# Seventeen attention heads turned by PE instead of by a DMA copy and DVE, and a new order of group 0

**Profiler page.** How to read it: one execution, slowest core, us unless ns; L and a number is a source line. 1 busy time by engine, 2 the same in 40 slices (tenths; PEclk the granted TensorE clock), 3 DMA queues, 4 the chain that set the end, 5 groups by cost and what they waited for, 6 DMA issues and landing times.

```text
span 700.4 us, 10616 instructions
## 1 busy us (share of the span) xinstructions
PE 591.9 (85%) x3771; PEld 511.1 (73%) x3771; DVE 570.1 (81%) x874; ACT 388.7 (55%) x834; POOL 343.7 (49%) x310
## 2 busy tenths in 40 slices
PE   8899999999999938839899885756999894778897
PEld 4698898888888927728788775646778783776584
DVE  3659999999999949977999987894999995845763
ACT  3766566667655528544558544753566752623471
POOL 2211114423423486963373686967265549663543
PEclk9999999999999978969999996996999997779899
DMA  9505223353523582512822284441262248010843
GB/s 200 175 12 138 64 61 81 73 121 68 136 60 70 167 232 61 155 31 61 244 62 61 61 292 111 116 99 31 60 185 61 62 134 270 1 65 0 312 190 128
DMA packets 51740, 78.95 MB, mean 113 GB/s; under 512 B 5220, under 2 KB 44008, under 8 KB 47592
## 3 DMA queue, kind: packets, MB, share of 16 engines
q1 hardware_dynamic: 46504, 43.28, 27.1%
q0 software_dynamic: 4608, 34.74, 14.4%
q10 hardware_dynamic: 576, 0.26, 0.1%
HBM read 47.59 MB, written 0.26 MB: 68 GB/s over the span
## 4 chain that ended last, share of the span: by engine, by line
PE 33%; DVE 32%; POOL 15%; issue 10%; ACT 7%; DMA 3%; DVEq 0%; POOLq 0%; ACTq 0%
PE ps_av L572 14%; PE ps_s L572 11%; DVE chunk_max L1599 10%; DVE pt_lo L1326 5%; DVE leaf L1588 5%; POOL leaf L1753 5%; DVE pt_lo L445 4%; PE ps_ring L850 4%; PE ps_m L572 3%; ACT prob L1233 3%; POOL leaf L1757 2%; DMA w_room<-down_k_dram,idx 2%; POOL leaf L1776 2%; ACT pt_hi L1158 2%; POOL pt_lo L445 2%
## 5 line engine op out<-in xcount | busy, mean ns | idle before, releaser
L1233 ACT ACTIVATE prob<-ps_s,neg_max 128x1024 f32<-128x1024 f32 x128 | 141.6, 1112 | 123.3 <-DVE neg_max L1684 123.2
L572 PE MATMUL ps_av<-pt_hi,c_hi 128*128 128x256 f32 x512 | 156.6, 306 | 59.1 <-DVE x_sb L1630 31.8
L1599 DVE TENSOR_REDUCE chunk_max<-ps_s 128x1 f32<-128x1024 f32 x128 | 150.9, 1218 | 2.8 <-PE ps_s L572 2.7
L572 PE MATMUL ps_av<-pt_lo,c_hi 128*128 128x256 f32 x512 | 151.1, 295 | 0.0
L572 PE MATMUL ps_av<-pt_hi,c_lo 128*128 128x256 f32 x512 | 151.0, 295 | 0.0
L572 PEld LDWEIGHTS ps_av<-pt_hi,c_hi 128*128 128x128 f32 x512 | 104.7, 204 | 63.5 <-issue 60.4
L572 PE MATMUL ps_s<-ct_hi,q_hi 128*128 128x512 f32 x256 | 113.5, 443 | 7.3 <-POOL ct_lo L1722 4.3
L1326 DVE TENSOR_TENSOR pt_lo<-ps_ring,pt_hi 128x512 fp32r<-128x512 f32 x140 | 93.3, 687 | 31.7 <-ACT pt_hi L1158 30.9
L572 PEld LDWEIGHTS ps_av<-pt_lo,c_hi 128*128 128x128 f32 x512 | 105.0, 205 | 0.4
L572 PEld LDWEIGHTS ps_av<-pt_hi,c_lo 128*128 128x128 f32 x512 | 104.6, 204 | 0.0
L572 PE MATMUL ps_s<-ct_hi,q_lo 128*128 128x512 f32 x256 | 102.4, 400 | 0.0
(11 more groups left out here) (311 smaller groups left out, 1037.6 us busy)
## 6 DMA issues: line engine op xcount, KB each, us to landing
pt_lo<-prob SPq DMA_DIRECT2D x232, 128.0 KB, 3.4
stage<-ctx_t_dram SPq DMA_DIRECT2D x16, 256.0 KB, 4.1
stage<-ctx_rows_dram SPq DMA_DIRECT2D x16, 256.0 KB, 4.0
leaf<-w_v_dram SPq DMA_DIRECT2D x1, 512.0 KB, 6.9
leaf<-w_o_dram SPq DMA_DIRECT2D x1, 512.0 KB, 9.2
dec<-decay_dram SPq DMA_DIRECT2D x1, 512.0 KB
nw<-node_w_dram SPq DMA_DIRECT2D x1, 510.0 KB
wsm<-w_small_dram SPq DMA_DIRECT2D x1, 448.0 KB
```

The source lines that it names most:

```text
L572: return nc.tensor.matmul(o, l, r, start=start, stop=stop)
L1233: nc.scalar.activation(prob[:, n % 2, 1024 * e:1024 * (e + 1)], ps_s[:, 1024 * e:1024 * (e + 1)], ACT.Exp, bias=neg_max[:, n:n + 1], accum ...
L1599: nc.vector.reduce_max(chunk_max[:, n % 2, e:e + 1], ps_s[:, 1024 * e:1024 * (e + 1)], axis=AXX)\
```

**Starting point.**

- time, median of 3 (lowest to highest): 700.94 us (697.73 to 703.0)
- profiled execution: time, span: 702.21 us, 700.4 us
- mean granted PE clock: 0.932 of full
- busy: PE, PE weight load: 591.9 us (85%), 511.1 us (73%)
- busy: DVE, ACT, POOL: 570.1 us (81%), 388.7 us (55%), 343.7 us (49%)
- chain that ended last: PE, DVE, POOL, issue: 33%, 32%, 15%, 10%

**Reference program.**

```python
x = x + xattn(layernorm(x), ctx, ctx, w_q, w_k, w_v, w_o)
#   scores = einsum('bhqd,bhkd->bhqk', q, k) * scale      128 queries x 2048 keys, 16 heads, 4 items
#   attn   = softmax(scores)
#   out    = einsum('bhqk,bhkd->bhqd', attn, v)  then  @ w_o
x = x + retention(layernorm(x), ...)
x = x + leaf_network(x, ...)     # gathers each row's leaf weights: q, k, v and f tables
```

**Modification.** A head that is turned in slot 29 or later, in slot 13, 14, 15, 0, 1, 2 or 3 of its 16, is no longer moved: heads 27 to 33, 43 to 49 and 59 to 61 have groups 0 and 1 turned by PE, as groups 2 and 3 are, with the lower parts on DVE. 41 heads stay moved. For these, the turned group 0 is stored as (s j r), so that the block transposition writes whole rows of 32, and ACT and POOL read it in the permuted order; group 1 keeps its layout. POOL takes the lower part of group 0 ahead of the leaf work at the second place of its slot, not behind it. The counts of the semaphore waits follow.

```diff
@@ -173,7 +173,8 @@
 
 def moved(head):
 
-    return FIRST_MOVED <= head < END_MOVED
+    slot = head + 2
+    return FIRST_MOVED <= head < END_MOVED and not (slot > 28 and slot % H in (13, 14, 15, 0, 1, 2, 3))
 
 
 def groups_turned(head):
@@ -183,7 +184,12 @@
 
 def moved_before(head):
 
-    return head - FIRST_MOVED
+    return sum(moved(n) for n in range(head))
+
+
+def turns_ahead(head):
+
+    return moved_before(head) - moved(head - 1)
 
 
 def ring_items(slot):
@@ -425,7 +431,7 @@
 
         def has_moved(n):
 
-            return S[f"moved{n % 2}"], 64 * (moved_before(n) // 2 + 1)
+            return S[f"moved{n % 2}"], 64 * sum(moved(i) for i in range(n % 2, n + 1, 2))
 
         def turned_room(n, g):
 
@@ -439,10 +445,23 @@
 
             return (c + 2) % CH
 
-        def take_lower(eng, n, g):
+        def turned_view(n, g):
+
+            return turned_room(n, g).rearrange("p (s j r) -> p s j r", s=4, j=KPC) if g == 0 else \
+                turned_room(n, g).rearrange("p (j r s) -> p s j r", j=KPC, s=4)
+
+        def in_order(n, g):
+
+            return turned_view(n, g).rearrange("p s j r -> p j r s")
+
+        def by_query(ap):
+
+            return ap.rearrange("p (j r s) -> p j r s", j=KPC, s=4)
+
+        def lower_part(eng, n, g):
 
             o = moved_group(n, g)
-            return eng.tensor_tensor(pt_lo[o], turned_room(n, g), pt_hi[o].bitcast(F32), ALU.subtract)
+            return eng.tensor_tensor(by_query(pt_lo[o]), in_order(n, g), by_query(pt_hi[o].bitcast(F32)), ALU.subtract)
 
         def halved(b, t):
 
@@ -524,8 +543,8 @@
                 sp.wait_ge(S["exp_done"], 2 * n + 1)
                 if n // 2 >= 2:
                     sp.wait_ge(S["av_done"], 2 * (n // 2 - 2) + 2)
-                if moved(n - 2):
-                    sp.wait_ge(S["blocks_turned"], 2 * moved_before(n - 2) + 2)
+                if turns_ahead(n):
+                    sp.wait_ge(S["blocks_turned"], 2 * turns_ahead(n))
                 room = pt_lo[moved_half(n)].bitcast(F32).rearrange("p (s c) -> p s c", s=4)
                 for a in (0, 2, 1, 3):
                     sp.dma_start(room[32 * a:32 * (a + 1)], prob[:, n % 2, 256 * a:256 * (a + 1)])\
@@ -853,8 +872,8 @@
             def context_half(pair, half_no):
 
                 b = pair // PPB
-                if half_no == 1 or not moved(2 * pair + 1):
-                    pe.wait_ge(S["ring_free"], BY_DVE[("T", 2 * pair + 1, 2 * half_no + 1)])
+                if half_no == 1:
+                    pe.wait_ge(S["ring_free"], BY_DVE[("T", 2 * pair + 1, 3)])
                 else:
                     lower_parts(pair)
                 if pair % PPB == 0:
@@ -868,8 +887,12 @@
 
             def lower_parts(pair):
 
-                pe.wait_ge(S["low_dve"], moved_before(2 * pair + 1) + 1)
-                pe.wait_ge(S["low_pool"], moved_before(2 * pair + 1) + 1)
+                for n in (2 * pair, 2 * pair + 1):
+                    if moved(n):
+                        pe.wait_ge(S["low_pool"], moved_before(n) + 1)
+                        pe.wait_ge(S["low_dve"], moved_before(n) + 1)
+                    else:
+                        pe.wait_ge(S["ring_free"], BY_DVE[("T", n, 1)])
 
             def first_tile(pair):
                 return 0 if pair == PAIRS - 1 else KT // 2
@@ -1160,7 +1183,7 @@
             def upper_moved(n, g):
 
                 act.wait_ge(S["blocks_turned"], 2 * moved_before(n) + g + 1)
-                nc.scalar.copy(pt_hi[moved_group(n, g)], turned_room(n, g)).then_inc(S["upper_moved"], 1)
+                nc.scalar.copy(by_query(pt_hi[moved_group(n, g)]), in_order(n, g)).then_inc(S["upper_moved"], 1)
 
             def take_context(pair):
 
@@ -1579,19 +1602,14 @@
             def turn_blocks(n):
 
                 dve.wait_ge(*has_moved(n))
-                if moved(n - 2):
-                    dve.wait_ge(S["low_pool"], moved_before(n - 2) + 1)
+                if turns_ahead(n):
+                    dve.wait_ge(S["low_pool"], turns_ahead(n))
                 rows = pt_lo[moved_half(n)].bitcast(F32).rearrange("p (s k j) -> p s j k", s=4, j=KT // 2)
                 for g in range(2):
-                    if g and moved(n - 1):
-                        dve.wait_ge(S["low_dve"], moved_before(n - 1) + 1)
-                    nc.vector.transpose(turned_room(n, g).rearrange("p (j r s) -> p s j r", j=KPC, s=4),
-                                        rows[:, :, KPC * g:KPC * (g + 1), :]).then_inc(S["blocks_turned"], 1)
-
-            def lower_moved(n, g):
-
-                dve.wait_ge(S["upper_moved"], 2 * moved_before(n) + g + 1)
-                take_lower(nc.vector, n, g).then_inc(S["low_dve"], 1)
+                    if g and moved_before(n):
+                        dve.wait_ge(S["low_dve"], moved_before(n))
+                    nc.vector.transpose(turned_view(n, g), rows[:, :, KPC * g:KPC * (g + 1), :])\
+                        .then_inc(S["blocks_turned"], 1)
 
             def max_half(n, e):
                 dve.wait_ge(S["s_done"], CH * n + 2 * e + 2)
@@ -1685,7 +1703,8 @@
                                             negate=True).then_inc(S["negmax_ready"], 1)
                 if trs:
                     if moved(tr):
-                        lower_moved(tr, 1)
+                        dve.wait_ge(S["upper_moved"], 2 * moved_before(tr) + 2)
+                        lower_part(nc.vector, tr, 1).then_inc(S["low_dve"], 1)
                     else:
                         lower(tr, 0)
                         lower(tr, 1)
@@ -1729,6 +1748,12 @@
                 nc.gpsimd.tensor_tensor(c_lo[:, o, :], by_key_tile(stage[:, c, :]), c_hi[:, o, :].bitcast(F32),
                                         ALU.subtract)\
                     .then_inc(S["c_split"], 1)
+
+            def lower_moved(n):
+
+                pool.wait_ge(S["blocks_turned"], 2 * moved_before(n) + 2)
+                pool.wait_ge(S["upper_moved"], 2 * moved_before(n) + 1)
+                lower_part(nc.gpsimd, n, 0).then_inc(S["low_pool"], 1)
 
             def gather_up(b, t):
 
@@ -1889,8 +1914,8 @@
                     gather_down(b, 1)
                     gather_down(b, 2)
                 elif k == "gather_up01":
-                    pool.wait_ge(S["low_pool"], moved_before(H * b + 25) + 1)
-                    pool.wait_ge(S["low_dve"], moved_before(H * b + 25) + 1)
+                    pool.wait_ge(S["low_pool"], moved_before(H * b + 26))
+                    pool.wait_ge(S["low_dve"], moved_before(H * b + 26))
                     gather(b, 0)
                     gather(b, 1)
                 elif k == "gather_down01" and not last:
@@ -1960,12 +1985,10 @@
                 if s % H == 3 and s // H < B:
                     split_c(CH * (s // H))
                     split_c(CH * (s // H) + 1)
+                if moved(s - 2):
+                    lower_moved(s - 2)
                 for k, b in steps_at(POOL_AT, s, 1):
                     rest(k, b)
-                if moved(s - 2):
-                    pool.wait_ge(S["upper_moved"], 2 * moved_before(s - 2) + 1)
-                    pool.wait_ge(S["blocks_turned"], 2 * moved_before(s - 2) + 2)
-                    take_lower(nc.gpsimd, s - 2, 0).then_inc(S["low_pool"], 1)
 
 
 # ---- launch: one core; the host only lays data out ----
```

**Forecast.** The prediction took PE (busy 85% of the span) and DVE (81%) to share the limit. It summed 48 us of PE idle less 21 us of transposes less 7 us of new waits to a 20 us gain: likeliest 681 us, range 665 to 698.

**Effect.** Change in run time: -7.4%.

The kernel after takes 649.7 us (median of 4, 646.89 to 650.45) against 701.97 us in the same comparison; the ratio is 0.926, interval 0.921 to 0.931. Its profiled execution took 649.48 us, with a span of 647.6 us. The time fell by 52 us; 681 us had been forecast, with a lower end of 665.

The account below looks back on a forecast made before the run.

Parts of the forecast that it names:

- these five waits: Slots 30, 46, 62: DVE waits for copies, 24.1 us, PE idles 31.8 us; slots 34, 50: PE waits about 8 us for GpSimd.
- the price of PE's extra transposes: Eight more PE transposes in each of 17 heads: 0.15 us each, 1.2 us a head, 21 us in all, part filling DVE-bound time.
- 48 us of PE idle: PE's idle time in slots 30, 34, 46, 50 and 62, about 48 us, whose releaser disappears when the heads go back to PE.
- 7 us of new waits: GpSimd's leaf network chain and the key splits behind it, which ran beside the stalls, now surface: 7 us.
- the order of group 0: In the other 41 heads, group 0 written in rows and read with a stride: no price known, counted as nothing, some risk.
- 1 us a head as a risk: Strided group 0 reads on ACT and GpSimd cost about 1 us on 41 heads, GpSimd's waits stay: 720 us; slower: 0.08.
- PE lacking the context product's operand: In slots 30, 46 and 62, PE lacks this operand while a moved head's copies are late, and idles 31.8 us.

**Why the prediction was wrong: direction right, size too small.**

**What the time came from.** The main cause is that five slots of 18 to 20 us, in which PE stood, fell to about 7.6 us, 55 us together. (A slot is one head's stretch of the pipeline.) In three of them DVE waited 7.3 to 9.0 us for the DMA copies of one head that came behind gathers of the leaf rows. With the gathers cut to a quarter of their bytes the copies landed in 3.2 us and not in 10.3 us, and two of the three slots fell from 18.1 and 18.8 us to 10.8 us with no head taken off the copies. In the other two PE waited 8 us for GpSimd's subtraction behind a fold; moving that subtraction ahead of the fold, and nothing else, brought these slots from 17.8 and 18.4 us to 8.4 us and the kernel from 699.2 to 677.1 us. The prediction had named these five waits and what ends them on DVE and GpSimd, and that part held.

**The step that failed was the price of PE's extra transposes.** The prediction summed 48 us of PE idle less 21 us for eight more transposes in each of 17 heads (0.15 us of busy time each, 1.2 us a head) less 7 us of new waits. It said that part of the 21 us would fill time in which DVE was slower, and yet subtracted all of it, as if it lay on the path. With these transposes done twice, and nothing else changed, the kernel took 5.5 us more, at most 0.3 us a head: a quarter of the price. Two things hold of the rest. Eight transposes more raised PE's busy time by 0.68 us a head and not by 1.2 us, and most of that filled gaps of PE.

By heads, the miss is this. The seven heads behind the five waits, or in the same pair, were to give 39 us by the prediction's prices (48 less seven times 1.2); put back alone, they gave 48 us (651.7 against 699.6 us). The other ten were to cost 12 us; they gave 19 us (632.5 against 651.7 us). So all 17 gave 67 us where these prices make 27; the order of group 0 then took 15 us back, which leaves the 52 us measured.

**What PE's clock gave back.** A wait of 8 us on PE had 4 us of work at half clock behind it (granted clock 0.50, context matmuls every 0.21 us and not every 0.12 us), which cost about 1.7 us; the prediction had counted the waits alone. In the kernel after, PE's transposes are 19.1 us longer busy (104.4 against 85.3 us), but the three groups of context matmuls are 18.1 us shorter busy (440.6 against 458.7 us), as the mean granted clock rose from 0.932 to 0.984.

**Of the 7 us of new waits about 4 us came.** PE's waits for DVE's normalised input of the leaf network grew from 6.8 to 10.6 us; with the 17 heads on PE and nothing else changed they stayed at 6.8 us. PE's idle time as a whole fell by 54.7 us, more than the 48 us counted.

**Gains that the prediction left out.** A moved head also costs DVE a subtraction of two SBUF operands, 0.68 us when GpSimd is idle, but 4.30 us in slot 29, where it began during a GpSimd product of 4.61 us. On PE's path the same subtraction reads PSUM and takes 0.69 us. Over the whole span this standing came to 32.8 us in the kernel before, 26.5 us with the seven heads on PE and 10.3 us with all 17, so the ten heads took 16 us of it away. A sixth wait of PE, 6.95 us for GpSimd's subtraction of head 61 behind a product of 5.02 us, was not counted either; it gave some 3.5 us of the ten heads' 19. How much of the others' gain is the standing and how much the DVE transpositions saved wasn't measured apart.

**The order of group 0 was counted as nothing, and cost 15 us.** The prediction had no row for a strided read and named 1 us a head as a risk. Changed alone, the new order made the kernel 2.5% slower (717.5 us); with the 17 heads on PE and the old order kept the kernel took 634.7 us against 649.7 us, 0.37 us for each of the 41 heads. The permuted read takes ACT 0.52 us and GpSimd 0.26 us longer, the permuted write saves DVE 0.06 us. ACT's longer cast holds up its cast of the last group turned by PE, and DVE waits for that: 42.4 us in all, against 27.7 us with the old order. This term went the other way than the miss: had the order been left alone, the forecast would have been off by 46 us and not by 31 us.

**A detail of the mechanism was wrong too.** The prediction had PE lacking the context product's operand while the copies were late. The releaser in the list of waits was DVE's addition into x, not the copied head: the addition stood behind the transpositions that waited for the copies (they began at 259.20 us, after 9.00 us of waiting, the addition at 261.60 us), and PE, waiting for the PSUM room that the addition frees, went on at 262.09 us. A wait of DVE for one head held up what another pair needed.

**The place of GpSimd's subtraction** was worth 22 us on its own and nothing beside the set of heads (632.5 and 634.7 us without and with it). Both parts take away the same waits for GpSimd.

**What to carry to other kernels.**

When PE idles 7 to 12 us at a few places, price the wait at its length plus what the half clock costs behind it (here about 1.7 us each), and price added work on that engine only where it has no gaps: here 1.2 us of summed records a head cost at most 0.3 us. List all waits of a kind: a sixth of 7 us stood in the same trace. Measure each part of a bundled change by itself: two parts that cure the same wait don't add up, and one part of this change took back 15 us that no total would have shown. Before a layout is turned to please the writer, count its readers: one write gained 0.06 us, two reads lost 0.78 us.

**What the runs showed of the hardware.**

- A SyncE copy of 128 KB took 3.4 us to land as a rule, and 10.3 to 11.3 us while gathers from GpSimd's queue kept the 16 DMA engines busy (73% of their time from 411 to 425 us); a quarter of the gathers' bytes brought it back to 3.2 us.
- A DVE subtraction with both operands in SBUF, begun while a GpSimd instruction ran, ended 0.5 to 0.6 us behind that instruction in both kernels where I looked: 4.30 and 2.62 us for work of 0.68 us. One with an operand in PSUM stayed at 0.69 us. The Trainium skill, SBUF — State Buffer, "Who interferes with whom", says this: a DVE instruction with two SBUF inputs contends with a GpSimd instruction that reads SBUF, the ports that they share are an exclusive lock, and the order of issue decides which of the two blocks. The trace agrees, with the GpSimd instruction first in both.
- A cast on ACT that reads SBUF with a step of 128 float32 elements took 1160 ns for 512 elements, against 642 ns in order. The same step cost a GpSimd subtraction 20% (1557 against 1298 ns). The Trainium skill, GPSIMD Engine Reference, "Performance pitfalls for Q7 kernels", gives about 50% for reads with a step of over 8 bytes in programs for GpSimd's own cores; here one of two operands of a built-in instruction was strided, and the measured 20% decides for this case.
- Behind each of six waits of PE of 7 to 11.5 us the granted clock was 0.50 (the 1.2 GHz level) over the next 4 us of work, in which context matmuls followed each other every 0.21 us; at full clock it was every 0.12 us.
